# A top-64 attention kernel: the first maxima searched in quarters, the ranking run over 32 candidates, from group 44 on

### What is the reference?

```python
dots = jnp.einsum('bhid,bhjd->bhij', q, k) * QK_SCALE        # 8 batches, 16 heads, 512 x 516
dots = jnp.einsum('hg,bgij->bhij', W_pre_th, dots)
dots = jnp.where(causal[None, None], mask_value, dots)
top = jax.lax.top_k(dots, TOPK)[0]                           # TOPK = 64
vk = top[..., -1:]
dots = jnp.where(dots < vk, mask_value, dots)
attn = jax.nn.softmax(dots, axis=-1)
attn = jnp.einsum('hg,bgij->bhij', W_post_th, attn)
out = jnp.einsum('bhij,bhjd->bhid', attn, v)
```

### What was edited?

In groups 44 to 63 of a batch (364 to 516 columns) the search for the first 8 maxima runs on each quarter of the row alone, and its 4 x 8 results are the candidates. The first 8 maxima of the row, the replacement and the second 8 maxima are then taken from these 32 columns. At the batch's end one more instruction counts in how many of the 20 x 4 quarters the eighth candidate is not above the wanted value, and the flag asks for all of them. The other groups keep their instructions.

```diff
+PARTS = 4
+SPLIT_FROM = 44
...
+        cand = sb("cand", [P, GPB - SPLIT_FROM, 8 * PARTS])
+        parts_ok = sb("parts_ok", [P, 1])
...
+            def searched(n):
+                return candidates(n) if is_split(n) else near[n % 2][:, 0:group_width(n)]
...
                     for n in ranked:
-                        dve.wait_ge(tk, at[n])
-                        at[n] = step(nc.vector.max(top[n % 2][:, 0:8], near[n % 2][:, 0:group_width(n)]))
-                for r in range(1, WINDOW // 8):
-                    for n in ranked:
-                        row = near[n % 2][:, 0:group_width(n)]
-                        dve.wait_ge(tk, at[n])
-                        at[n] = step(nc.vector.match_replace(out=row, in_to_replace=top[n % 2][:, 8 * r - 8:8 * r],
-                                                             in_values=row, imm_value=-FMAX))
+                        if is_split(n):
+                            piece = group_width(n) // PARTS
+                            dve.wait_ge(tk, at[n])
+                            for i in range(PARTS):
+                                at[n] = step(nc.vector.max(candidates(n)[:, 8 * i:8 * i + 8],
+                                                           near[n % 2][:, i * piece:(i + 1) * piece]))
                     for n in ranked:
                         dve.wait_ge(tk, at[n])
-                        at[n] = step(nc.vector.max(top[n % 2][:, 8 * r:8 * r + 8], near[n % 2][:, 0:group_width(n)]))
+                        at[n] = step(nc.vector.max(top[n % 2][:, 0:8], searched(n)))
+                    for n in ranked:
+                        rest = near[n % 2][:, 0:8 * PARTS] if is_split(n) else searched(n)
+                        dve.wait_ge(tk, at[n])
+                        at[n] = step(nc.vector.match_replace(out=rest, in_to_replace=top[n % 2][:, 0:8],
+                                                             in_values=searched(n), imm_value=-FMAX))
+                    for n in ranked:
+                        rest = near[n % 2][:, 0:8 * PARTS] if is_split(n) else searched(n)
+                        dve.wait_ge(tk, at[n])
+                        at[n] = step(nc.vector.max(top[n % 2][:, 8:WINDOW], rest))
...
             def mark_batch(i):
                 kept = key[:, i % 2, FIRST_TOP:GPB]
+                split = key[:, i % 2, SPLIT_FROM:GPB].unsqueeze(2).to_broadcast([P, GPB - SPLIT_FROM, PARTS])
+                nc.vector.scalar_tensor_tensor(
+                    out=near[0][:, 0:PARTS * (GPB - SPLIT_FROM)].rearrange("p (n q) -> p n q", q=PARTS), in0=cand[:, :, 7:8 * PARTS:8], scalar=1.0, in1=split, op0=ALU.mult,
+                    op1=ALU.is_le, accum_out=parts_ok[:, 0:1])
                 chain(nc.vector.tensor_scalar(found[:, FIRST_TOP:GPB], kept, 0.0, None, ALU.is_gt, ALU.add,
                                               accum_out=worst[:, 0:1]))
-                nc.vector.tensor_scalar(flag[:, i:i + 1], worst[:, 0:1], GPB - FIRST_TOP - 0.5, None,
+                nc.vector.tensor_scalar(flag[:, i:i + 1], worst[:, 0:1], parts_ok[:, 0:1],
+                                        GPB - FIRST_TOP + PARTS * (GPB - SPLIT_FROM) - 0.5, ALU.add,
                                         ALU.is_gt).then_inc(flagged, 1)
```

More of the change, by code:

```diff
@@ L1517, in row_max, with is_split, candidates @@
                     nc.vector.reduce_max(rmax[:, col(n)], row, axis=AX.X).then_inc(max_done, 1)
+            def is_split(n):
+                return n % GPB >= SPLIT_FROM
+            def candidates(n):
+                return cand[:, n % GPB - SPLIT_FROM, :]
+            def searched(n):
+                return candidates(n) if is_split(n) else near[n % 2][:, 0:group_width(n)]
             def select_pair(n0):
```

### What does the profiler show before the change?

The page is one execution under the profiler, slowest core; times in us unless marked ns, Lnnn a source line. Parts: engine busy times, 40 slices in busy tenths (PEclk is TensorE's granted clock), DMA queues, the critical chain, the costliest instruction groups (busy, mean ns, idle before and its releaser), DMA issues. The chain is left out here.

```text
span 2285.0 us, 55636 instructions
## 1 busy us (share of the span) xinstructions
PE 2040.8 (89%) x16059; PEld 1325.7 (58%) x16060; DVE 1765.2 (77%) x6818; ACT 1602.4 (70%) x4676; POOL 938.0 (41%) x2739
## 2 busy tenths in 40 slices
PE   7995799899989998899899988998899889974997
PEld 3433456666666666666666666666666666663433
DVE  6565389968996899689968996899689958984346
ACT  4442589858985888589768875897689768951542
POOL 3001455454544554555355435553554356321000
PEclk9997799999999999999999999999999999997998
DMA  6002012111211121112111211121112101302002
GB/s 180 0 0 88 18 46 63 44 26 44 63 44 26 44 63 44 26 44 63 44 27 44 63 44 26 45 62 44 26 45 63 44 24 48 70 24 89 1 0 74
DMA packets 113219, 104.72 MB, mean 46 GB/s; under 512 B 34448, under 2 KB 110864, under 8 KB 112912
## 3 DMA queue, kind: packets, MB, share of 16 engines
q1 hardware_dynamic: 108000, 96.65, 16.6%
q10 hardware_dynamic: 4912, 4.46, 0.6%
HBM read 19.14 MB, written 12.71 MB: 14 GB/s over the span
## 5 line engine op out<-in xcount | busy, mean ns | idle before, releaser
L1054 PE MATMUL bankC<-R,E 128*128 128x128 f32 x2560 | 352.0, 287 | 46.9 <-POOL R L1416 46.9
L1054 PEld LDWEIGHTS bankC<-R,E 128*128 128x128 f32 x2560 | 338.3, 202 | 85.1 <-POOL R L1416 51.8
L1038 PE MATMUL bankB<-raw,mixpre 128*128 128x76 f32 (+37 forms) x1024 | 354.7, 434 | 20.4 <-DMA raw<-SC 20.3
L1254 ACT ACTIVATE S<-bankB,aim_first 128x68 f32<-128x68 f32 (+56 forms) x456 | 232.8, 514 | 87.8 <-PE bankB L1038 87.2
L1514 DVE TENSOR_SCALAR_CACHE_REDUCE S<-S,minus_thr 128x68 f32<-128x68 f32 (+56 forms) x456 | 217.7, 514 | 94.1 <-POOL minus_thr L1400 93.5
L1391 POOL TENSOR_TENSOR S<-S,diagmask 128x8 f32<-128x8 f32 x512 | 116.6, 233 | 409.1 <-ACT S L1254 353.0
L1568 DVE SCALAR_TENSOR_TENSOR E<-S,limit,E 128x68 f32<-128x68 f32 (+56 forms) x456 | 234.1, 549 | 37.6 <-ACT E L1280 9.0
L1416 POOL TENSOR_SCALAR R<-mixpost,rinv 128x128 f32<-128x128 f32 x512 | 187.6, 379 | 183.8 <-DVE rinv L1572 183.4
L1027 PE MATMUL bankD<-KT,QT 64*64 64x132 f32 (+8 forms) x2304 | 190.5, 405 | 66.5 <-ACT SC L1243 37.4
L1280 ACT ACTIVATE E<-S,nmax 128x12 f32<-128x12 f32 (+56 forms) x512 | 241.7, 535 | 0.0
L1080 PEld LDWEIGHTS bankM<-PT,V 128*64 128x64 f32 x5120 | 180.3, 138 | 97.9 <-issue 90.5
(11 more groups left out here) (178 smaller groups left out, 3927.7 us busy)
## 6 DMA issues: line engine op xcount, KB each, us to landing
X_first<-in_L_attn_x_dram ACTq DMA_DIRECT2D x8, 512.0 KB, 9.7
x<-X_first SPq DMA_DIRECT2D x8, 512.0 KB, 2.9
xt<-x SPq DMA_DIRECT2D x32, 128.0 KB, 2.3
x<-xt SPq DMA_DIRECT2D x32, 128.0 KB, 2.4
X_last<-x SPq DMA_DIRECT2D x8, 512.0 KB, 6.6
out_dram<-X_last SPq DMA_DIRECT2D x8, 512.0 KB, 2.8
raw<-SC SPq DMA_DIRECT2D x8, 258.0 KB, 3.0
raw<-SC SPq DMA_DIRECT2D x8, 254.0 KB, 3.0
```

Of the source, the lines that this page charges most:

```text
L1038: last = nc.tensor.matmul(bankB[n % 2][:, 0:wide(n)], W.mixpre[:, :], raw[n % RAWS][:, 0:wide(n)], start=True, stop=True)
L1054: last = nc.tensor.matmul(bankC[n % 2][:, jb * P:(jb + 1) * P], E[n % EBUFS][:, jb * P:(jb + 1) * P], R[n % RBUFS][:, :], start=True, stop ...
L1254: nc.scalar.activation(S[n % SBUFS][:, 0:wide(n)], src, ACT.Identity, bias=W.aim_first[:, group(n)]).then_inc(S_out, 1)
```

### How long did it take before?

| | before |
|---|---|
| median of three runs | 2283.63 us |
| the profiled execution, its time | 2286.81 us |
| its span in the trace | 2285.0 us |
| mean granted TensorE clock | 0.952 |
| TensorE busy | 2040.8 us (89%) |
| VectorE busy | 1765.2 us (77%) |
| ScalarE busy | 1602.4 us (70%) |
| GpSimd busy | 938.0 us (41%) |

### Did it help?

Change in run time: -2.5%.

The changed kernel took 2225.54 us (median, 2224.71 to 2228.97), 57.4 us less than the 2282.93 us of the kernel before that was timed beside it. The ratio is 0.9749 with a 95% interval of 0.973 to 0.9767. The profiled execution took 2228.97 us, its span is 2227.2 us. TensorE has the same 16059 matmul records in both traces, and the serial phase's searches do not appear in the trace after: no batch was computed again.

What follows compares the result with a forecast made beforehand. The prediction held VectorE and TensorE both nearly full in the wide groups, VectorE leading at the batch's end. Of 64 us less VectorE work, 5 us a batch, 40 in all, would arrive: 2243 us, range 2212 to 2277.

Steps and rivals of the forecast that it cites:

- Where the kernel is bound: In the wide groups VectorE and TensorE both run nearly full; at the batch's end VectorE leads, busy 28.81 of 30 us.
- VectorE's work: Ranking a pair of wide groups saves 0.7 to 1.1 us; 0.8 for ten pairs in eight batches makes 64 us.
- The larger mark at the batch's end: The enlarged check at each batch's end costs VectorE under 0.3 us, eight times.
- The share that arrives: Limited by TensorE's 7.8 us idle and some 5 us clock loss per batch: 5 us a batch, 40 in all.
- Mostly out of the wait for R: The 40 us gain comes mostly from TensorE's wait for R, which hangs on the vector chain.
- The clock: In the 90 us of wide groups TensorE loses some 5 us per batch to a reduced clock.
- The way to slower: The 32 candidates miss a needed maximum, a batch is computed again: about 2470 us or more; slower had chance 0.10.
- The likeliest case: The whole kernel takes 2243 us; faster had chance 0.81, same 0.09, slower 0.10.
- Two other readings: Follow-up rivals: the shorter chain from a pair's scores to its R gave the gain, or VectorE alone sets the pace.

### Why the prediction's range held and its gain was too small

The main cause of the 57.4 us: at the end of each of the eight batches TensorE waits for VectorE's in-order stream, and the change lets that stream arrive earlier. TensorE's wait for R, the mixing matrix that GpSimd scales with VectorE's result, fell from 46.9 to 22.9 us, its wait for qk, the next tile's projected queries and keys, from 27.8 to 10.3, and its busy time by 16.1 us; together 57.6 of the 57.8 us of span. That the end of the batch is the place is shown by two splits of like size: restricted to the last four groups of a batch the split took 21.5 us off VectorE's work and 28.6 us off the time, restricted to groups 44 to 53 it took 25.2 us off the work and 4.0 us off the time. Restricted to groups 54 to 63 it took 50.0 us off.

Point by point:

- **Where the kernel is bound.** The prediction said that both engines are nearly full in the wide groups, 44 to 63, and that VectorE leads at the batch's end, where TensorE waits for R. That held. In the fourth batch the last eight groups took 33.3 us with VectorE busy 31.87 of them, and 29.3 us after the change.
- **VectorE's work.** It said 64 us; 71.4 us were removed. A pair at 460 and 468 columns went from 3.40 to 2.28 us, a saving of 1.12, just past the 0.7 to 1.1 it gave. The eight quarters took 1.45 us against 1.5 forecast. For three short passes it took 0.8 to 1.2 us from a pair of steps of 0.42 us, three of which are 1.26; they took 0.83, less than 0.3 us each. The average was sized too low at the wide end: it said 0.8 us for all pairs, and the ten came to 71.4 / 80 = 0.89. The split of groups 54 to 63 alone removed 48.2 / 40 = 1.2 us a pair, that of groups 44 to 53 alone 25.2 / 40 = 0.63. The larger mark at the batch's end, put at under 0.3 us, held: in the fourth batch VectorE's next instruction starts 2.46 us behind the last reciprocal, and it was 2.18 before.
- **The share that arrives.** This step failed in size: it said 5 us of 8 per batch, 40 in all; about 7.2 of 8.9 arrived. It counted TensorE's idle time and clock loss in the 90 us of wide groups and held that nothing could be won in the next batch's narrow groups. By the ends of VectorE's pairs, groups 44 to 63 became 50.3 us shorter over the eight batches, more than the 40, and the first eight groups of the following batches 8.4 us, where it had none. The first score of a batch stands behind VectorE too: a sum of squares, queued behind the last pair, frees a buffer for ScalarE, which then copies qk and frees the bank. In the fourth batch TensorE waited 2.01 us there before and 0.38 us after.
- **"Mostly out of the wait for R".** No: R gave 24.0 us, well under half. The wait for qk gave 17.5, and TensorE's busy time 16.1.
- **The clock.** It reckoned with some 5 us of clock loss per batch in the wide stretch. That loss did shrink. In the last four groups of the fourth batch the granted clock, a mix of 1.2 and 2.4 GHz, was 0.82, and TensorE waited 3.8 us for R there; after the change it waited 2.1 us, and the clock there was 0.88. The 24 matmuls behind the wait took 3.78 + 4.36 us before and 3.59 + 3.60 after; sixteen and eight of their kind took 2.03 + 3.60 us a little later, at a granted clock of 1.00. Over the span the clock lost 2285.0 x (1 - 0.952) = 109.7 us of full speed before and 2227.2 x (1 - 0.961) = 86.9 after. These 22.8 us bound what the clock gave, since part of the slow time was idle. That it gave all of the 16.1 us of busy time is inferred from TensorE's program being the same. The Trainium skill, "TensorE: Matmul & The Clock Gate", section "HAM oscillation — how this bites in real kernels", tells that waits between pieces of work throttle the array again, and counts the penalty as half the throttled time. The trace agrees in kind: the slow matmuls stand right behind the wait, and with a shorter wait there are fewer of them.
- **The way to slower.** It feared that the 32 candidates would miss a needed maximum and a batch would be computed again, for about 2470 us or more. No batch was computed again.

So the range of 2212 to 2277 us held the 2225.54, but it was wide: it allowed for any gain from some 6 to 71 us. The likeliest case of 2243 was 17 us too high, from two terms that both erred low: 64 for 71.4, and 5/8 for 0.80.

Two other readings fell. A search over the whole row put back behind the instruction that releases R, with its result unused, brought 80.6 us of work and 62.2 us of time back, so it is not the latency within a pair that was gained. And leaving out a further 30.8 us of VectorE work in the same groups gave only 13.5 us, so VectorE does not set the pace alone.

Work added in groups 44 to 53 of the changed kernel costs 20.2 us for 36.5, while removing 25.2 us there from the kernel before gave only 4.0. Both go through VectorE's idle time in groups 54 to 59, where it waits for scores. The removal raised it from 5.4 to 18.4 us over the eight batches, and groups 54 to 59 became 13.6 us longer; the added work lowered it from 26.3 to 6.3 us, and the rest of it came through. What stays open is what fixes the pace of the scores in these six groups; no run takes it apart further.

### What carries over to other kernels?

Where two in-order engines are both over 90% busy, ask at which point one has run out of work that does not depend on the other. Here a microsecond taken from VectorE's stream in the four groups ahead of that point gave 28.6 / 21.5 = 1.3 us, and one taken more than forty microseconds ahead of it gave 4.0 / 25.2 = 0.16, because VectorE then waited in the groups between. A cheap way to find out is to apply the same cut to one part of the loop at a time. Look also for small instructions queued behind the long ones there (here a sum of squares of 1.22 us), since what they release may start the next stage. And count a faster clock into the gain when the idle time removed stood ahead of slow matmuls.

### What did the runs show of the hardware?

A search for 8 maxima fills 153 ns beyond its columns when taken alone (674 ns at 516 columns, 222 at 68), yet eight in a row, four of 115 and four of 117 columns, took 1.53 us. At 1.01 ns a column that leaves (1.53 - 0.94) / 8 = 74 ns for each, half the fixed part. The Trainium skill, "VectorE: DVE Perf Modes", section "The TRN2 errata — SBUF-src ops pay a fixed extra latency per instruction", says that many small tiles pay a latency each which one large tile pays once. The trace agrees, with 74 ns of it for each short search in a row of them.

Each of the three steps over the 32 candidates, done for two groups, moved VectorE's stream on by 0.23 to 0.31 us. So the ranking of a pair of groups took 0.83 us, where the two whole-row searches and the replacement at 460 and 468 columns took 3.40 us. The 1.45 us for the quarters are what the change pays for it.

TensorE's matmuls right behind an idle stretch ran slower. Sixteen matmuls that took 2.03 us at a granted clock of 1.00 took 3.78 us behind a wait of 3.79 us, where the clock of ten microseconds was 0.66, and 3.59 us behind one of 2.14 us, where it was 0.83.
